# Output products ahead of the next batch's Fourier pieces in each unit of the output stage

### What is the reference?

```python
# layer 0
xp = einsum('bchw,mc->bmhw', x, w_in)              # 256 -> 16 channels
fs = fftshift(fft2(xp, norm='ortho'))
enh = (abs(fs) + EPS) * gain * exp(1j * angle(fs)) # gain from angle/radius weights
x_enh = ifft2(ifftshift(enh), norm='ortho').real
x = x + einsum('bmhw,cm->bchw', x_enh, w_out)
# layer 1
y = groupnorm(x); y = 2x2 mean of y                # 256x256 -> 128x128
y, gate = split(w_in1 @ y); y = silu(depthwise3x3(y))
y = 0.5 * (bidirectional scan over rows + over columns)
y = w_out1 @ (y * sigmoid(gate))
out = x + resize(y, 2x, 'bilinear')
```

### What was edited?

In the loop over the 64 units of stage E, PE's calls of `fourier` for the unit's pieces move from ahead of the unit's output products to behind them. The order of work on the other engines and all waits stay as they are.

```diff
                     for i in range(64):
                         p, h = divmod(i, 2)
                         n, u = 32 * b + p, 64 * b + i
-                        if other is not None:
-                            for m in pieces_of(i):
-                                fourier(other, m)
                         pe.wait_ge(s["up_ready"], n + 1)
                         pe.wait_ge(s[f"xe_in{p // 2 % 2}"], 64 * (8 * b + p // 4 + 1))
                         pair = [(2 * u + e) % 3 for e in range(2)]
...
                             last = mm(bank[:, 2 * pair[r // 2] + r % 2, :], wxe[g32, p % 2, h * P:(h + 1) * P], xe_c[p // 2 % 2][g32, :],
                                       start=False, stop=True)
                         last.then_inc(s["up_ps"], 1)
+                        if other is not None:
+                            for m in pieces_of(i):
+                                fourier(other, m)
                 leave(pe, k)
```

### What does the profiler show before the change?

The page is one execution under the profiler, slowest core; times in us unless marked ns, Lnnn a source line. Parts: engine busy times, 40 slices in busy tenths (PEclk is TensorE's granted clock), DMA queues, the critical chain, the costliest instruction groups (busy, mean ns, idle before and its releaser), DMA issues.

```text
span 4484.7 us, 39806 instructions
## 1 busy us (share of the span) xinstructions
PE 3741.4 (83%) x12644; PEld 1625.4 (36%) x12644; DVE 3324.2 (74%) x4760; ACT 1748.4 (39%) x2430; POOL 400.1 (9%) x428
## 2 busy tenths in 40 slices
PE   4448689897888779987989959988789869997988
PEld 1116333333444323332444423333344433433332
DVE  3345479997777559988777758989777756898776
ACT  4543367782111147775111137778011104574000
POOL 0000000002211000001211100000311100002221
PEclk6669889998999989998999979999899989998999
DMA  9991688798898888788989898878898873456999
GB/s 334 312 321 50 209 303 284 255 316 306 333 334 319 321 315 280 264 289 289 358 327 326 326 332 294 283 258 310 316 333 329 321 268 117 127 171 224 407 410 403
DMA packets 355645, 1308.84 MB, mean 292 GB/s; under 512 B 43254, under 2 KB 45046, under 8 KB 289902
## 3 DMA queue, kind: packets, MB, share of 16 engines
q1 hardware_dynamic: 223342, 870.02, 56.2%
q10 hardware_dynamic: 132096, 436.28, 25.5%
HBM read 840.57 MB, written 465.58 MB: 291 GB/s over the span
## 4 chain that ended last, share of the span: by engine, by line
PE 56%; DMA 15%; DVE 12%; issue 7%; ACT 6%; ACTq 1%; POOL 1%; SPq 1%; DVEq 0%; POOLq 0%
PE bank L711 13%; PE bank L679 10%; PE bank L642 7%; PE bank L714 4%; DMA Z<-gate_d 4%; PE bank L660 4%; PE bank L663 3%; DMA ring<-in_x 3%; PE bank L562 3%; DVE ring L1288 3%; PE bank L594 2%; DMA Y<-proj_d 2%; PE bank L602 2%; PE bank L584 2%; PE bank L575 2%
## 5 line engine op out<-in xcount | busy, mean ns | idle before, releaser
L711 PE MATMUL bank<-Z,wup 128*128 128x512 f32 x2048 | 977.3, 618 | 105.6 <-DVE ring L1288 61.2
L1288 DVE TENSOR_TENSOR ring<-ring,bank 128x1024 f32<-128x1024 f32 x512 | 601.4, 1216 | 372.3 <-PE bank L714 367.9
L711 PEld LDWEIGHTS bank<-Z,wup 128*128 128x128 f32 x2048 | 392.7, 197 | 584.6 <-issue 422.9
L642 PE MATMUL bank<-Z,wpool 128*128 128x512 f32 x1024 | 500.3, 612 | 106.8 <-issue 58.1
L732 ACT ACTIVATE Z<-ring 128x2048 bf16<-128x2048 f32 x256 | 487.7, 1905 | 116.4 <-ACT Z L739 56.8
L679 PE MATMUL bank<-Y,taps 128*128 128x512 f32 x1040 | 473.4, 597 | 4.3 <-ACT Y L857 4.3
L1016 DVE TENSOR_TENSOR Z<-ring 128x1024 f32<-128x1024 f32 x256 | 312.1, 1219 | 191.1 <-DMA ring<-in_x 188.8
L938 POOL TENSOR_TENSOR Y<-Y,Z 128x512 f32<-128x512 f32 x128 | 174.3, 1362 | 3026.8 <-DMA Z<-gate_d 3026.5
L562 PE MATMUL bank<-ring,wproj 128*32 128x512 f32 x2048 | 303.4, 719 | 117.3 <-DMA ring<-in_x 74.0
L642 PEld LDWEIGHTS bank<-Z,wpool 128*128 128x128 f32 x1024 | 194.4, 194 | 408.7 <-issue 329.1
L660 PE MATMUL bank<-Y,wscan 128*128 128x512 f32 x512 | 307.8, 683 | 19.4 <-ACT Y L854 19.4
(11 more groups left out here) (163 smaller groups left out, 4334.4 us busy)
## 6 DMA issues: line engine op xcount, KB each, us to landing
ring<-in_x SPq DMA_DIRECT2D x512, 1024.0 KB, 8.1
out<-ring ACTq DMA_DIRECT2D x256, 1024.0 KB, 8.3
Z<-pool_d SPq DMA_DIRECT2D x256, 512.0 KB, 4.7
pool_d<-Z SPq DMA_DIRECT2D x128, 512.0 KB, 3.8
proj_d<-Z ACTq DMA_DIRECT2D x128, 256.0 KB, 5.9
sum_d<-Z SPq DMA_DIRECT2D x128, 256.0 KB, 4.3
gate_d<-Z ACTq DMA_DIRECT2D x128, 256.0 KB, 4.2
Z<-sum_d ACTq DMA_DIRECT2D x128, 256.0 KB, 6.1
```

What stands on the lines that cost most here:

```text
L642: mm(dst, wpool[:, h, o * P:(o + 1) * P], pl[j % 2][:, h, :], start=h == 0, stop=False)
L711: mm(bank[:, 2 * pair[e] + m, :], wup[:, h * P:(h + 1) * P], up[p % 2][:, a:a + 512], start=True, stop=False)
L1288: tt(xv, xv, bank[:, 2 * pair:2 * pair + 2, :].rearrange("p k n -> p (k n)"), ALU.add).then_inc(s["added"], 1)
```

### How long did it take before?

| what | value |
|---|---|
| median of 3 runs | 4486.11 us (4462.87 to 4495.03) |
| profiled execution | 4486.45 us, span 4484.7 us |
| PE busy | 3741.4 us (83% of the span) |
| DVE busy | 3324.2 us (74%) |
| ACT busy | 1748.4 us (39%) |
| POOL busy | 400.1 us (9%) |
| DMA mean | 292 GB/s |
| mean granted TensorE clock | 0.918 |
| chain that ended last | PE 56%, DMA 15%, DVE 12%, issue 7%, ACT 6% |

### What was predicted before the run?

The prediction took the loop products, adds, products as the bound, with neither engine full. Some 15 us a stage gained, less 2 us at the start and 2 to 4 at the end, gave about 10, 30 in three: 4456 us, range 4420 to 4494.

### What happened to the run time?

Faster: a run takes 1.1% less time than it did.

The kernel with the output products first takes 4434.13 us (median of 4, 4431.90 to 4439.21) against 4486.92 us (4 runs) before: ratio 0.9889, 95% interval 0.9868 to 0.9910, so 52.8 us or 1.1% faster. The profiled execution has a span of 4437.4 us against 4484.7 us.

The account below looks back on a forecast made before the run.

Parts of the forecast that it names:

- PE's stream is only shifted by one unit, and most units don't change: Output stages of the first three batches: products and pieces alternate as before, shifted by one; no work added, most units unchanged.
- Behind the products the gap between two pieces of one bank shrinks to the copy, about 0.9 us: Two-piece units: PE's gaps of 1.73, 1.74 and 7.74 us shrink to bank emptying and hand-over, about 0.9 us.
- Products no longer wait for pieces, but part returns at the second half of the products: Waits of 5.03 and 3.55 us go; much returns as second-half products need the previous unit's first add (4.49 us before).
- It matters where a unit has two pieces, or where DVE has long gain work: Output-stage units with two pieces or long gain work behind their adds: 2 to 4 us for five, 1 us for two or three.
- Some 15 us a stage in the loop: Gain within each output stage with pieces, before the ends: 2 to 4 us for five units, 1 us for two or three.
- The start of a stage costs 2 us: Stage start: the first piece ran 10 us ahead of the first products and now comes behind them, costing 2 us.
- The end costs 2 to 4 us: Stage end: the last piece ends after the last products; its emptying and store must land first, costing 2 to 4 us.
- the stops named: PE's waits the prediction listed: 1.73, 1.74 and 7.74 us between pieces of one bank, 5.03 and 3.55 us at pieces.
- The sum, 4456 us with most of the chance within 1%: Whole kernel: net about 10 us a stage, 30 in three, giving 4456 us; chance within 1% 0.61.
- the likeliest case: Whole kernel: a time within 1% of before, chance 0.61; faster by over 1% had 0.33, slower 0.06.
- the ends, priced at 4 to 6 us a stage: Stage start and end together: 2 us for the first piece, 2 to 4 us for the last piece's emptying and store.
- The other side: DVE sets the pace, all stalls return at second-half products, only the ends are paid, 5 us a stage: 4501 us; slower 0.06.

### Why was the prediction right in direction and too small?

**The main cause.** In an output stage a unit is one slab: PE makes its products, DVE adds them. A piece is a part of the next batch's Fourier transforms, done on PE between the products; ACT copies its bank out, and DVE does the gain work that some pieces wait for. In the old order a unit's pieces stood ahead of its products on PE, in the new one behind them. In the old order PE stood in front of pieces that waited for copies on ACT, or for gain work on DVE, which in turn stood behind the adds of the unit just before; and while PE stood there, the next unit's products, which lacked nothing, stood behind the piece. One such stop can be followed in the timeline of the kernel before:

```profile
2219.37 1.14 PE L714 MATMUL bank<-Z,wxe 32*128 32x512 f32 x8
2220.65 2.35 DVE L1288 TENSOR_TENSOR ring<-ring,bank 128x1024 f32<-128x1024 f32 x2 [1.97 <-PE bank L714]
...
2222.92 0.42 DVE L1057 SCALAR_TENSOR_TENSOR Z<-Z 128x256 f32<-128x256 f32 x1
...
2223.91 0.28 DVE L1061 TENSOR_SCALAR Z<-Z 128x256 f32<-128x256 f32 x1
2224.23 0.63 ACT L788 ACTIVATE Z<-Z 128x512 f32<-128x512 f32 x1 [6.09 <-DVE Z L1061]
...
2224.86 0.58 ACT L768 ACTIVATE Z<-bank 128x512 f32<-128x512 f32 x1
...
2225.54 2.04 PE L602 MATMUL bank<-inv,Z 128*128 128x256 f32 x4 [5.03 <-issue]
```

The last products of a unit end, DVE adds (2.35 us), then does a part of the gain work, ACT takes the root of that (0.63 us) and only then copies the piece's bank (0.58 us), and PE, idle for 5.03 us, starts the next piece in that bank (the view ends at 2227 us, so it shows four of the piece's eight instructions). The profile calls the wait "issue"; the releaser is found by following the copy (L768) that ends just before. In the new order the next unit's products, 4.6 us of PE, run in that time, and the same piece started without a wait (the second half of the products behind it then waited 2.86 us for DVE):

```profile
2197.62 1.14 PE L711 MATMUL bank<-Z,wxe 32*128 32x512 f32 x8
2198.69 2.00 PE L602 MATMUL bank<-inv,Z 128*128 128x256 f32 x8
```

Over the three output stages with pieces, idle time in front of pieces fell from 110.8 to 8.7 us, and idle time in front of products rose from 18.5 to 73.2 us: about half is given back, as the second half of a unit's products needs the first add of the unit before and DVE is then still at its gain work. These net 47.4 us are most of the gain. Between the first unit's adds and the last the three stages took 58.0 us less; the rest of that is 4.7 us of PE's busy time and 5.8 us at the end, where PE in the old order stood 2.49 us a stage for the last adds and in the new one runs its last piece in that time (0.56 us left). Behind the last adds 4.3 us went back, and the stages together are 54.3 us shorter. Most of PE's 13.9 us less of busy time, 9.2 us, lies ahead of the first unit's adds, which end no sooner for it.

Point by point:

- *PE's stream is only shifted by one unit, and most units don't change.* Right. Where a unit has one piece and no gain work is near, units stay 6.4 us long.
- *Behind the products the gap between two pieces of one bank shrinks to the copy, about 0.9 us.* Right: it measured 0.73 us in every such place, where 1.73, 1.74 and 7.74 us had stood. With only ACT's copies moved ahead of the store of the unit before, in the old order, the kernel gained 0.41% (4472.13 against 4490.01 us), so the copies' place is somewhat over a third of the effect; with the new order and the copies made to wait for the adds of the products just ahead again, 0.74% was left of 1.11%.
- *Products no longer wait for pieces, but part returns at the second half of the products.* Right in kind. In the middle stage there were ten such waits of 0.9 to 3.2 us after the change; before it there was one of 4.49 us and two of about 1 us or less.
- *It matters where a unit has two pieces, or where DVE has long gain work.* Right as to the places. Each of the ten stops a stage in front of pieces stood in a unit with two pieces (48.5 us over the three stages) or one or two units behind gain work (62.2 us). Either place alone was worth as much as both: with one working piece to a unit the order was still worth 52.9 us (4460.36 against 4407.43 us), about half of it in the two units a stage in which that dealing brings the last gain work together; with the gain work cut to 4 of 128 columns and the two-piece units kept, 56.6 us (4376.61 against 4320.05 us), with 56.4 us of stops at pieces falling to 8.7 us. No run took both away, so that nothing would be left then is not shown. The gain work need not be long: cut short, it still left stops of 3.95 us behind it. Its length decides how much returns at the products: 54.7 us more with all of it, 1.1 us with it cut short.
- *Some 15 us a stage in the loop.* The net of stops and returns was close, 15.8 us a stage (47.4 / 3), but in part by luck: the stops named came to 19.8 us where the middle stage had 36.5 us of them, and 18.2 us a stage returned. By the ends of DVE's adds the loop gained more, 22.2, 19.6 and 17.0 us. The sum had no term for PE's slow stretch behind a long stop, which shows there as 1.6 us a stage less of busy time (4.7 / 3) at a granted clock of 0.97 instead of 0.96, nor for the last piece running while DVE adds, 1.9 us a stage.
- *The start of a stage costs 2 us.* Wrong: it cost nothing. The adds of the first unit end 26.1, 25.8 and 27.2 us after the start in the old order and 26.1, 26.2 and 25.9 us in the new, and those of the second 4.5 us later in both. In either order DVE upsamples further rows before its first adds, and the first piece runs in that time.
- *The end costs 2 to 4 us.* Too much: the time from the last adds to the next stage grew by 1.7, 0.4 and 2.2 us, and this is made up for by the last piece, which no longer stands in front of the last adds (1.9 us a stage).
- *The sum, 4456 us with most of the chance within 1%.* 4434 us lies in the range, but by its median the likeliest case was not the one that came (1.1% faster, with an interval of 0.9 to 1.3%). A gain of 10 us a stage was forecast and 18.1 us came (54.3 / 3). The largest part of the difference is the ends, priced at 4 to 6 us a stage, which cost nothing on balance; PE's busy time and the stops make up the rest.

The other side, in which every stop returns at the products, is half true: 54.7 of 102.1 us returned. What stays open is how much of the idle time at pieces each single wait made: the runs part off the copies' place behind the store (0.4%) but not the copies behind ACT's root from the gain work itself; for those there is the stop shown above and no run of their own.

### What carries over to other kernels?

When one engine works through two kinds of work in turn, look which kind waits for results that other engines make behind the kind just done; put the ready kind between, so that its run covers the hand-over. Count the waits in front of each kind by itself, since a wait can come back in front of the other kind: it did for half here, where DVE was still busy, and hardly at all with DVE's gain work cut short. A wait that the profile calls "issue" is worth following to the copy or flag that ends just before it.

### What did the runs show of the hardware that was not expected?

PE's rate after a stop had no term in the forecast sum. In the kernel before, the eight matmul instructions of a piece took 3.75 us after 7.74 us of idle time and 1.97 us after 1.74 us. Windows over the later piece, then over the earlier one (the clock is the third number from the end):

```profile
2345.50:2349.20 3.70, 3.70 (x9) 2.98 (x10) 0.00 (x0) 0.00 (x0) 0.00 (x0) 0.50 0.85 359
```

```profile
2303.60:2305.50 1.90, 1.90 (x9) 1.74 (x10) 1.07 (x1) 0.00 (x0) 0.88 (x1) 1.00 1.02 381
```

The granted clock was 0.50 behind the long stop, which is the 1.2 GHz level, and 1.00 behind the short one, 2.4 GHz. The Trainium skill, page "TensorE: Matmul & The Clock Gate", section "Part 1: The HAM clock gate", names 1.2 GHz and 2.4 GHz as the two states of the array's clock; the two windows agree. The length of one stop doesn't tell which it will be: in the kernel after, four matmul instructions took 3.78 us behind 2.86 us of idle time (granted clock 0.50) and 1.99 us behind 2.88 us (1.00). With the order changed and the gain work cut short, where only four stops of 0.73 us are left in the middle stage behind the first adds, the granted clock was 1.00 from there to the last adds, against 0.96 before and 0.97 with the order changed alone.
